# A vision tower with two mixtures of experts: gate values spread to all partitions by DMA through DRAM instead of by matmuls

## The chip, the cores and the metric

The kernel runs on one core of a Trainium2 chip. The metric is device microseconds of one execution of the whole program, which computes all 64 images; less is better.

## The reference

Each image of 3 x 224 x 224 becomes 196 patch tokens and a class token of width 128. They pass four transformer layers (attention with 8 heads, MLP of 256), a layer norm, get a second class token (198 tokens), and pass four blocks: a retention attention, a first mixture of experts, a linear attention, and a second mixture. The mixtures are what the change touches:

```
# first mixture, hidden 512; the second: hidden 256, relu, gate bias
xn = layer_norm(x, ln_g, ln_b)
probs = softmax(einsum('bsd,de->bse', xn, Wg))
top_p, top_i = top_k(probs, 2)
conf = top_p / top_p.sum(-1)
h = gelu(einsum('bsd,edh->bseh', xn, W1) + b1)
o = einsum('bseh,ehd->bsed', h, W2) + b2
combined = sum over the two chosen experts of conf * o
```

All 8 experts are computed for all tokens; a gate value (the weight of the expert, 0 if it is not chosen) multiplies each expert's output.

## The kernel before

Two images (396 token columns, `NC`) make a unit of work, held with the 128 features on the partitions. Two groups of buffers, A and B (`groups[0]`, `groups[1]`), each work on their own unit. A loop on the chip has 4 iterations; an iteration has 4 rounds, written out; in a round each group takes one unit through the whole tower. The iteration ends with a barrier of all engines, after which semaphores are cleared.

The order in which each engine runs the operations of the two groups is made ahead of time. `stream()` lists the operations of a group, each with its engine, its latency, its step and a favour from the table `TIMES`, and what it follows; `merged()` plays the two lists against each other with these numbers and a few constants (`HANDOVER`, `YIELD`, `AHEAD`) and gives `ORDER`, which every engine's program walks through. Engines wait for semaphores, and each one runs its queue strictly in order, so an instruction that waits holds all behind it, of both groups.

A mixture (`moe_ops`) goes so for each expert e: `up` matmuls (L973) into PSUM banks 0 and 1 in turn, `hid_relu` or `hid_tanh` on ScalarE (L1123), `down` matmuls (L996) into bank 2 or 3, then on VectorE `term` (L1304), which adds the bias and multiplies with the gate values in all partitions, and `acc` (L1309). The gates come from `gate` (TensorE, L965), `top` and `gates` (VectorE, L1257 to L1297). They have tokens on the partitions. To bring an expert's gates to all 128 partitions exactly, `gates` cuts the fp32 value into three bf16 parts (`G.cc`), `gateT` (L986) transposes them, `ct_read` (ScalarE, L1128) copies them to SBUF, and for each expert `spread` (L980) multiplies them with a 0/1 matrix `expertb`, whose result `spread_read` (ScalarE, L1134) copies to `G.cb`, of which there are two slots (the buffer `G.q`).

The images for the next round are loaded by SyncE: where `ORDER` comes to `gate` of the second mixture, it waits for the group's `h` and issues 12 transfers (L533), each to 16 partitions of the arena. GpSimd at the same place of the order waits for all of them (`x_in`) and runs two copies (`spread_columns`, L542), which write the columns for `conv`. GpSimd's queue holds, after these copies, the memset of B's key padding (L1356, semaphore `zeroed`), without which ScalarE's first `k_read` of the next round (L1055) does not start.

Of the kernel before, what the change touches and what calls it, by code (L numbers as in the profile page):

```python
# [16 lines left out]
ALU = mybir.AluOpType  # L17
# [23 lines left out]
LH = 4  # L41
TW = 3 * TT
# [15 lines left out]
def constants():  # L58
# [9 lines left out]

    k = np.arange(D)
    c["expert"] = np.stack([np.repeat(((k % 32 == e) & (k < 96))[:, None], D, 1) for e in range(E)], 1).astype(np.float32)  # L70
# [17 lines left out]
class Group:  # L88
# [10 lines left out]
    "attn": {"av": (0.88, 0.81, 2252.1), "exp": (0.494, 0.381, 2727.2), "o_sum": (0.379, 0.276, -2485.9),  # L99
        "o_read": (0.336, 0.215, -2385.7), "o_scale": (0.351, 0.268, -3446.6), "proj": (0.5, 0.338,  # L100
        -2231.2), "proj_add": (0.417, 0.333, -831.8), "rsum": (0.766, 0.667, 7070.3), "st": (0.58, 0.46,
        -6800.6)},
    "conv": {"conv": (2.83, 2.66, 3809.8), "conv_h": (0.362, 0.302, 1091.7)},
    "linear": {"av": (0.88, 0.81, 542.3), "decay": (1.037, 0.954, -5801.9), "floor": (0.57, 0.487, -2947.9),
        "k_scale": (0.565, 0.505, -5912.6), "norm": (0.831, 0.668, 5786.4), "o_read": (0.481, 0.381,
        -5324.9), "proj": (0.829, 0.665, -1042.1), "proj_add": (0.56, 0.483, -3857), "q_scale": (0.559,
        0.499, -4902.1), "qk": (0.932, 0.769, -6126.2), "qk_square": (0.501, 0.401, -4084.5), "rnorm":
        (1.181, 1.096, -2153.2), "st": (0.915, 0.771, 1680.9), "v": (1.037, 0.873, -5816.8), "v_read":
        (0.597, 0.497, -1742.4)},
    "ln_full": {"center": (0.847, 0.665, 554.2), "center_read": (0.891, 0.761, -9161.2), "rstd": (1.081, 0.994,  # L110
        2011.4), "scale": (0.567, 0.484, -3975.5), "stat": (0.829, 0.665, 6184.7)},
    "ln_h": {"rstd": (0.745, 0.658, 1550.3), "scale": (0.36, 0.268, -3424), "square": (0.36, 0.258, 3905.8),
        "stat": (0.5, 0.3, 11904.6)},
    "ln_z": {"rstd": (1.082, 1.112, -5626.5), "scale": (0.567, 0.484, -1445.1), "square": (0.524, 0.423,
        6663.9), "stat": (0.829, 0.665, -1754.8)},
    "mlp": {"fc1": (0.498, 0.274, 2138.3), "fc2": (0.498, 0.335, -1890.9), "fc2_add": (0.423, 0.363,
        -5296.8), "gelu": (0.743, 0.633, 8841.5)},
    "moe": {"acc": (0.57, 0.487, 5503.4), "ct_read": (0.495, 0.405, -4698.5), "down": (0.828, 0.665,
        -15400.7), "gap_exp": (0.206, 0.113, 1382.4), "gate": (0.865, 0.721, -10265.2), "gateT": (0.35,
        0.179, -2274.2), "gates": (2.551, 2.465, 3516.6), "hid_relu": (0.591, 0.475, -4229), "hid_tanh":  # L120
        (0.591, 0.473, -8135.8), "spread": (0.331, 0.167, 549.4), "spread_read": (0.501, 0.381,
        -2627.4), "term": (0.629, 0.541, -1402.2), "top": (1.343, 1.272, -2480.5), "up": (0.828, 0.665,
        -9449)},
    "moe0_out": {"affine": (0.704, 0.608, 847.3), "out_add": (0.571, 0.511, 4046), "rstd": (1.081, 0.994,
        8669.1), "scale": (0.557, 0.497, 2586.8), "square": (0.532, 0.439, 10423.3), "stat": (0.828,
# [135 lines left out]
def moe_ops(add, last, n):  # L261
# [161 lines left out]
def tower_kernel(nc, x, conv_w, pos_t, vecs, w_qk, w_v, w_v_pad, w_p, w_fc1, w_fc2, w_ret, w_lin, coef, gates, gate_b,  # L423
# [4 lines left out]
    with ExitStack() as ctx:  # L428
# [337 lines left out]
        def bank(G, k):  # L766
            return G.ps[:, k, 0:NC]
# [687 lines left out]
```

## Time and profile before

| | |
|---|---|
| median of 3 runs | 7234.03 us (7209.97 to 7239.73) |
| profiled execution, its own time | 7215.41 us |
| its span in the trace | 7213.7 us |
| TensorE, ScalarE, VectorE, GpSimd busy | 87%, 70%, 51%, 8% |
| granted TensorE clock, mean | 0.974 |
| DMA | 105.28 MB, mean 15 GB/s |

A round takes some 435 us. In the profile a line number is that of the kernel before; PE is TensorE's matmuls, DVE VectorE, ACT ScalarE, POOL GpSimd, SPq SyncE's queue of transfers. A matmul's written length includes the time in the array, so that the next may start before its end; an fp32 matmul counts as two.

### The profile page before, as it was taken

What the parts mean: (1) busy time and instruction counts of PE and PEld (TensorE: products, weight loads), DVE (VectorE), ACT (ScalarE), POOL (GpSimd) and SP (SyncE); (2) the same over time, 40 slices, a digit from 0 to 9 for tenths busy, and PEclk for the clock granted to TensorE, in tenths of its full rate; (3) what the DMA queues carried; (4) which work ended last, traced back from release to release, by engine and by line L of the source; (5) the groups of instructions that cost most, each with busy time, mean ns of one, the idle gap of its engine ahead of it and who ended that gap; (6) DMA issues with size and microseconds to landing.
All of it is one profiled execution on the core that took longest, in us unless ns stands there. A gap on an engine that the chain in (4) does not pass through costs nothing. (4 is left out here: it accounts for less than half of the span.)

```text
span 7213.7 us, 115796 instructions
## 1 busy us (share of the span) xinstructions
PE 6242.7 (87%) x41828; PEld 4024.4 (56%) x41828; DVE 3670.8 (51%) x8793; ACT 5022.7 (70%) x10740; POOL 547.2 (8%) x624
## 2 busy tenths in 40 slices
PE   3889898988889889898988988889898898988989
PEld 3555555555555555555555555555555555555554
DVE  2636446364463645546355463645635456364554
ACT  0776758677586776868658687676866768677686
POOL 1001000010000101001010010100001000010100
PEclk9999999999899999999989999999998999999999
DMA  4001020100201002020010201102010020100202
GB/s 93 1 10 20 1 29 1 18 12 1 29 1 18 12 1 29 1 28 2 8 23 1 28 2 14 16 1 29 1 19 11 1 29 1 21 9 1 29 1 29
DMA packets 115700, 105.28 MB, mean 15 GB/s; under 512 B 8004, under 2 KB 113616, under 8 KB 114480
## 3 DMA queue, kind: packets, MB, share of 16 engines
q1 hardware_dynamic: 102096, 91.13, 10.2%
q10 hardware_dynamic: 13024, 6.49, 0.4%
q8 instruction: 355, 5.82, 0.3%
q14 instruction: 225, 1.84, 0.1%
HBM read 91.10 MB, written 6.49 MB: 14 GB/s over the span
## 5 line engine op out<-in xcount | busy, mean ns | idle before, releaser
L1123 ACT ACTIVATE workB<-psB,vec 128x396 f32<-128x396 f32 x768 | 446.1, 589 | 342.0 <-PE psB L973 339.4
L1123 ACT ACTIVATE workA<-psA,vec 128x396 f32<-128x396 f32 x768 | 446.8, 590 | 338.2 <-PE psA L973 328.1
L996 PE MATMUL psA<-workA,w 128*128 128x396 f32 x1536 | 646.5, 506 | 0.0
L996 PE MATMUL psB<-workB,w 128*128 128x396 f32 x1536 | 639.2, 500 | 0.0
L1071 ACT ACTIVATE workB<-psB 99x396 f32<-99x396 f32 x1024 | 458.4, 506 | 113.9 <-PE psB L855 104.7
L1196 DVE TENSOR_REDUCE negmB<-psB 99x4 f32<-99x788 f32 x512 | 485.9, 970 | 21.0 <-PE psB L830 20.8
L1196 DVE TENSOR_REDUCE negmA<-psA 99x4 f32<-99x788 f32 x512 | 483.4, 969 | 7.9 <-PE psA L830 7.7
L1071 ACT ACTIVATE workA<-psA 99x396 f32<-99x396 f32 x1024 | 457.1, 503 | 32.0 <-PE psA L855 31.2
L973 PE MATMUL psA<-workA,w 128*128 128x396 f32 x1024 | 433.1, 507 | 33.3 <-ACT workA L1123 33.3
L973 PE MATMUL psB<-workB,w 128*128 128x396 f32 x1024 | 429.5, 504 | 30.3 <-ACT workB L1123 21.7
L996 PEld LDWEIGHTS psB<-workB,w 128*128 128x128 f32 x1536 | 285.7, 190 | 211.9 <-issue 19.2
L855 PE MATMUL psA<-q_partsA,keysA 64*99 64x198 f32 x4096 | 314.0, 271 | 101.4 <-ACT workA L1071 97.7
L996 PEld LDWEIGHTS psA<-workA,w 128*128 128x128 f32 x1536 | 281.9, 191 | 194.2 <-issue 22.0
L855 PE MATMUL psB<-q_partsB,keysB 64*99 64x198 f32 x4096 | 322.6, 277 | 68.1 <-ACT workB L1071 61.5
L1304 DVE SCALAR_TENSOR_TENSOR workB<-psB,vec,qB 128x396 f32<-128x396 f32 x224 | 140.6, 628 | 453.3 <-PE psB L996 449.7
L855 PEld LDWEIGHTS psA<-q_partsA,keysA 64*99 64x99 f32 x4096 | 232.9, 164 | 221.7 <-issue 203.7
L1029 ACT ACTIVATE workB<-hB 128x198 f32<-128x198 f32 x288 | 99.3, 365 | 358.1 <-DVE hB L1166 205.4
L855 PEld LDWEIGHTS psB<-q_partsB,keysB 64*99 64x99 f32 x4096 | 239.1, 168 | 187.5 <-issue 169.0
L1020 ACT ACT_TABLE_LOAD x264 | 338.7, 1283 | 4.7
L1304 DVE SCALAR_TENSOR_TENSOR workA<-psA,vec,qA 128x396 f32<-128x396 f32 x224 | 140.8, 628 | 318.9 <-PE psA L996 317.0
L973 PEld LDWEIGHTS psA<-workA,w 128*128 128x128 f32 x1024 | 189.2, 191 | 180.9 <-ACT workA L1123 47.5
L796 PE MATMUL psB<-workB,meanm 128*128 128x198 f32 (+1 forms) x768 | 239.9, 406 | 50.8 <-ACT workB L1029 35.1
(377 smaller groups left out, 13388.4 us busy)
## 6 DMA issues: line engine op xcount, KB each, us to landing
arenaA<-in_x SPq DMA_DIRECT2D x204, 189.0 KB, 9.6
arenaB<-in_x SPq DMA_DIRECT2D x204, 189.0 KB, 9.9
w<-in_m_w SPq DMA_DIRECT2D x2, 2048.0 KB
out<-workB ACTq DMA_DIRECT2D x16, 198.0 KB
out<-workA ACTq DMA_DIRECT2D x16, 198.0 KB
w<-in_m_w SPq DMA_DIRECT2D x2, 1024.0 KB
wqk<-in_w_qk SPq DMA_DIRECT2D x1, 1024.0 KB
fc<-in_w_fc SPq DMA_DIRECT2D x2, 512.0 KB
```

The costliest lines, as they stand in the source:

```text
L796: pe.matmul(o, meanm[:, :], G.sq[:, cols], start=True, stop=True)\
L855: mm = pe.matmul(G.ps[0:TT, (2 * i + half) % 3, kt * TOK:(kt + 1) * TOK], keys[r, 2 * grp + par, keys_of], G.q_parts[r, 2 * part + grp, b ...
L973: pe.matmul(bank(G, r % 2), w1[n][:, i, :], src[:, :], start=True, stop=True)\
L996: pe.matmul(bank(G, 2 + e % 2), w2[n][:, i, :], G.hid[:, i % 4, :], start=(f == 0), stop=(f == ft - 1)).then_inc(S["down"], 1)
L1020: act.preload_act_table_set("natural_log_exp_and_others")
L1029: act.activation(G.sq[:, cols], (G.h if kind == "ln_h" else G.z)[:, cols], ACT.Square).then_inc(S["sq"], 1)
L1071: act.activation(G.ring[0:TT, i % RING, :], G.ps[0:TT, i % 3, 0:2 * TOK], ACT.Exp, scale=HD ** -0.5).then_inc(S["exp"], 1)
L1123: act.activation(G.hid[:, i % 4, :], bank(G, r % 2), ACT.Gelu_apprx_tanh if n == 0 else ACT.Relu, bias=v("m0_b1" if n == 0 else "m1_b1", i ...
L1196: dve.tensor_reduce(G.negm[:, h0:h0 + 3:2, b, :], src, X, ALU.max, negate=True).then_inc(S["max"], 1)
L1304: dve.scalar_tensor_tensor(out=G.acc if i == 0 else G.sq, in0=bank(G, 2 + i % 2), scalar=v("m0_b2" if n == 0 else "m1_b2", i), in1=G.cb[:, ...
```

## The change

`expertb`, the three bf16 parts, the spread matmuls and their reads go. `gates` ends with the fp32 sum; `gateT` transposes it as fp32 to 8 partitions, `ct_read` copies it to `G.ct` (8 x 396). SyncE then stores it to a DRAM tensor `gate_rows` (`rows_out`) and, having waited for that store, loads row e to all 128 partitions (`cb_load`) into one of four slots (two in `G.q`, two new ones). Loads 0 to 3 follow the store at once; load e + 3 waits for term e - 1. In the second mixture each of the loads 0 to 5 is followed by two of the 12 image transfers. SyncE has a place in the planner now. All of `TIMES` and the constants are new, so rows move everywhere. Core of the diff:

```diff
@@ moe_ops
-    ring, hid, down, term = [], [], [], []
-    def bank_free():
-        return ring[-2:-1]
+    hid, down, term = [], [], []
...
-            u = add("pe", "up", m, last, *bank_free())
+            u = add("pe", "up", m, last, *hid[-2:-1])
             hid.append(add("act", up_name, m, u, *([down[m - 4]] if m >= 4 else [])))
-            ring.append(hid[-1])
             if m >= 2:
                 fill_down(m - 2)
             if m == 1:
                 ct = add("act", "ct_read", 0, add("pe", "gateT", 0, parts))
-        c = add("pe", "spread", e, ct, *bank_free())
-        cb.append(add("act", "spread_read", e, c, *([term[e - 2]] if e >= 2 else [])))
-        ring.append(cb[-1])
+                ct = add("sp", "rows_out", 0, ct)
+                for k in range(SLOTS):
+                    cb.append(add("sp", "cb_load" if n == 0 else "cb_load_x", k, ct))
+        if e + 1 >= 2 and e + SLOTS - 1 < E:
+            cb.append(add("sp", "cb_load" if n == 0 else "cb_load_x", e + SLOTS - 1, term[e - 1]))
@@ TIMES, moe (all other rows of the table change too)
-        0.179, -2274.2), "gates": (2.551, 2.465, 3516.6), "hid_relu": (0.591, 0.475, -4229), "hid_tanh":
-        (0.591, 0.473, -8135.8), "spread": (0.331, 0.167, 549.4), "spread_read": (0.501, 0.381,
...
+        0.473, -8310.3), "rows_out": (2.1, 0.5, 556.1), "cb_load": (2.6, 0.5, -1682), "cb_load_x": (2.6,
+        3, 1032.4), "term": (0.628, 0.545, -1546.5), "top": (1.349, 1.262, -2935.3), "up": (0.828,
@@ constants of the merge
-YIELD = 0.043
-AHEAD = -28.3
-LOAD_COUNTS = 0.083
+YIELD = 0.157
+AHEAD = -10.4
+LOAD_COUNTS = 0.091
@@ tensors
+        gate_rows = nc.dram_tensor("gate_rows", [NG, E, NC], F32).ap()
-            G.cb = G.q
+            more = sb(f"gate_rows{t}", [D, SLOTS - 2, NC])
+            G.cb = [G.q[:, 0], G.q[:, 1], *(more[:, k] for k in range(SLOTS - 2))]
-            G.ct = sb(f"ct{t}", [D, NC], BF16)
+            G.ct = sb(f"ct{t}", [E, NC])
@@ tensor: spread gone, gateT
-                                mm = pe.matmul(G.ps[:, 3, u * TT:(u + 1) * TT], G.cc[:, u, :],
-                                               identb[0:TT, 0:TT], start=True, stop=True)
+                                mm = pe.transpose(G.ps[0:E, 3, u * TT:(u + 1) * TT], G.lg[:, 2, u, :], ident[0:TT, 0:TT])
@@ vector: gates, term
-                            link(dve.tensor_tensor(gt, c1, c2, ALU.add))
-                            p1, p2, p3 = (G.cc[:, :, 32 * k:32 * k + E] for k in range(3))
-                            link(dve.tensor_copy(p1, gt))
-                            link(dve.tensor_tensor(r2, gt, p1, ALU.subtract))
-                            dve.tensor_copy(p2, r2).then_inc(S["mid"], 1)
-                            dve.wait_ge(S["mid"], at["mid"] + 1)
-                            dve.tensor_tensor(p3, r2, p2, ALU.subtract).then_inc(S["parts"], 1)
+                            dve.tensor_tensor(gt, c1, c2, ALU.add).then_inc(S["parts"], 1)
-                            dve.wait_ge(S["up_read"], at["up_read"] + (i + 1) * (ft + 1))
+                            rows = f"cb_in{i % SLOTS}"
+                            dve.wait_ge(S[rows], at[rows] + 16 * (i // SLOTS + 1))
@@ sync
-                    for g, (_, op, _, _, _, _, n, rnd, counts) in ORDER:
-                        if op == "gate" and n == 1:
-                            sp.wait_ge(groups[g].s["h"], counts["h"])
-                            load_images(sp, groups[g], (it * (NG * ROUNDS) + (rnd + 1) * NG + g) % (BATCH // NB))
+                    for g, (engine, op, i, _, _, _, n, rnd, counts) in ORDER:
+                        if engine != "sp":
+                            continue
+                        G, S = groups[g], groups[g].s
+                        at = {name: counts.get(name, 0) for name in NAMES}
+                        if op == "rows_out":
+                            sp.wait_ge(S["gateT"], at["gateT"] + 1)
+                            sp.dma_start(gate_rows[g], G.ct[:, :]).then_inc(S["gate_rows"], 16)
+                            continue
+                        sp.wait_ge(S["gate_rows"], at["gate_rows"] + 16)
+                        if i >= SLOTS:
+                            sp.wait_ge(S["term"], at["term"] + i - SLOTS + 1)
+                        sp.dma_start(G.cb[i % SLOTS], gate_rows[g, i:i + 1, :].to_broadcast([D, NC])).then_inc(S[f"cb_in{i % SLOTS}"], 16)
+                        if n == 1:
+                            sp.wait_ge(S["h"], at["h"])
+                            load_images(sp, G, (it * (NG * ROUNDS) + (rnd + 1) * NG + g) % (BATCH // NB), PIECES[2 * i:2 * i + 2])
```

Where the order stands at the places that matter. SyncE's queue at A's second mixture in the first round, before (the twelve image transfers of A; `ISA` sets an address and carries the wait):

```order
L533 ISA [waits h_A]
L533 DMA arenaA_49<-in_x 16x14x216
L533 ISA
L533 DMA arenaA_49<-in_x 16x14x216
L533 ISA
```

The same place in the changed kernel:

```order
L1354 DMA gate_rows<-ctA 8x396 [waits gateT_A,h_B]
L1359 DMA qA<-gate_rows 128x396 [waits gate_rows_A]
L530 ISA [waits h_A]
L530 DMA arenaA_49<-in_x 16x14x216
L530 ISA
L530 DMA arenaA_49<-in_x 16x14x216
L1359 DMA qA<-gate_rows 128x396 [waits gate_rows_A]
L530 ISA [waits h_A]
```

The image transfers of A, which waited for h alone, now follow the store of the gate rows and one row load in front of each pair.

ScalarE at the start of B's next round, changed kernel (L1107 is A's hidden read, L1032 and L1040 are B's reads of q and k; `zeroed_B` is signalled by GpSimd's memset of B's keys):

```order
L1107 ACTIVATE workA<-psA,vec 128x396 [waits down_A,up_psum_A]
L1032 ACTIVATE q_partsB<-psB,qk_alt,halves 128x396 [waits qk_psum_B] x2
L1040 ACTIVATE keysB<-psB,qk_alt,halves 128x2x197 [waits qk_psum_B,zeroed_B]
L1040 ACTIVATE keysB<-psB,qk_alt,halves 128x2x197 [waits qk_psum_B] x3
L1107 ACTIVATE workA<-psA,vec 128x396 [waits down_A,up_psum_A]
L1046 ACTIVATE vaB<-psB 99x32x16 [waits v_psum_B]
L1107 ACTIVATE workA<-psA,vec 128x396 [waits down_A,up_psum_A] x8
```

Seven of A's sixteen hidden reads stand ahead of B's first key read there and nine behind it; before, the read had six ahead of it and ten behind.

GpSimd at the same place, changed kernel:

```order
L539 COPY spareA<-arenaA 96x1568 [waits x_in_A,columns_B]
L539 COPY arenaA<-arenaA 96x1568 [waits columns_A]
L1328 MEMSET keysB 128x16 [waits conv_psum_B,columns_A]
L1335 TENSOR_SCALAR workB<-keysB,halves,qk_alt 128x2x197 [waits k_B,out_done_B]
```

These four stand in the same order in the kernel before: the memset of B's keys comes after A's two copies.

## Rows read from the trace of the kernel before

**Rows 1.** The page: span, busy time and instructions of each engine.
```profile
span 7213.7 us, 115796 instructions
...
PE 6242.7 (87%) x41828; PEld 4024.4 (56%) x41828; DVE 3670.8 (51%) x8793; ACT 5022.7 (70%) x10740; POOL 547.2 (8%) x624
```
**Rows 2.** Windows: stretch, PE, PEld, DVE, ACT, POOL busy, clock, DMA share, GB/s.
```profile
868.00:930.00 62.00, 60.26 (x195) 33.92 (x194) 15.30 (x47) 39.02 (x66) 0.00 (x0) 1.00 0.00 1
975.00:1016.00 41.00, 37.55 (x182) 20.71 (x182) 22.78 (x64) 23.63 (x47) 6.00 (x2) 1.00 0.61 64
```
**Rows 3.** Groups of instructions: busy, mean ns, idle before (group A's).
```profile
L1134 ACT ACTIVATE qA<-psA 128x396 f32<-128x396 f32 x256 | 127.8, 499 | 88.7 <-PE psA L980 88.7
...
L980 PE MATMUL psA<-ctA,expertb 128*128 128x396 bf16 x256 | 84.9, 332 | 9.5 <-ACT ctA L1128 9.5
```
**Rows 4.** Timeline of TensorE in a first mixture: start us, length us.
```profile
887.82 0.33 PE L980 MATMUL psB<-ctB,expertb 128*128 128x396 bf16 x1
887.99 0.83 PE L996 MATMUL psA<-workA,w 128*128 128x396 f32 x2
```
**Rows 5.** Waits: who for whom, us in total, times, longest.
```profile
PE psB L973 <- ACT workB L1123: 36.0, 52, 2.5
...
PE psA L980 <- ACT ctA L1128: 9.5, 16, 0.6
```
**Rows 6.** Timeline of SyncE's queue: the image issues of three second mixtures.
```profile
964.43 6.09 SPq L533 DMA_DIRECT2D arenaB<-in_x  x12
1003.04 6.29 SPq L533 DMA_DIRECT2D arenaA<-in_x  x12
...
1872.91 6.81 SPq L533 DMA_DIRECT2D arenaA<-in_x  x12
```
**Rows 7.** Timeline of all engines, A's second mixture beside B's next round.
```profile
1014.77 0.50 ACT L1128 ACTIVATE ctA<-psA 128x396 bf16<-128x396 f32 x1 [1.01 <-PE psA L986]
...
1018.64 2.82 PE L787 MATMUL psB<-spareB,cw 96*128 96x196 f32 x16
1018.84 0.63 DVE L1304 SCALAR_TENSOR_TENSOR q_bfA<-psA,vec,qA 128x396 f32<-128x396 f32 x1 [2.11 <-PE psA L996]
...
1024.75 2.87 POOL L542 COPY spareA<-arenaA 96x1568 f32<-96x1568 f32 x1 [32.50 <-DMA arenaA<-in_x]
...
1027.65 0.63 DVE L1304 SCALAR_TENSOR_TENSOR workA<-psA,vec,qA 128x396 f32<-128x396 f32 x1 [0.65 <-PE psA L996]
...
1028.32 2.66 DVE L1309 TENSOR_TENSOR q_bfA<-q_bfA,workA 128x396 f32<-128x396 f32 x1
...
1030.61 0.13 POOL L1356 MEMSET keysB<- 128x16 f32 x1
1030.77 2.39 ACT L1055 ACTIVATE keysB<-psB,qk_alt,halves 128x394 fp32r<-128x394 f32 x4 [0.94 <-POOL keysB L1356]
```
**Rows 8.** Timeline of VectorE: the gates' sum and the last part.
```profile
1012.53 0.19 DVE L1290 TENSOR_TENSOR lgA<-lgA 99x32 f32<-99x32 f32 x1
...
1013.42 0.19 DVE L1297 TENSOR_TENSOR ccA<-lgA,ccA 99x32 bf16<-99x32 f32 x1
```
**Rows 9.** Line L533: us from issue to landing; timeline: the last output store.
```profile
DMA to landing us min/median/max: 3.6/9.8/16.8
...
7209.59 0.30 ACTq L1145 DMA_DIRECT2D out<-workA  x1
```
**Rows 10.** Windows: twelve image pieces in flight; setup loads with the masks.
```profile
1003.00:1024.70 21.70, 20.94 (x94) 14.44 (x93) 10.69 (x41) 10.55 (x22) 0.00 (x0) 1.00 1.05 117
...
28.00:31.00 3.00, 0.00 (x0) 0.00 (x0) 0.00 (x0) 0.00 (x0) 0.00 (x0) 1.00 1.04 366
```
**Rows 11.** Timeline: B's first mixture, the ct read and the first term.
```profile
861.67 0.50 ACT L1128 ACTIVATE ctB<-psB 128x396 bf16<-128x396 f32 x1
...
868.23 0.63 DVE L1304 SCALAR_TENSOR_TENSOR q_bfB<-psB,vec,qB 128x396 f32<-128x396 f32 x1 [5.25 <-PE psB L996]
```
**Rows 12.** Timeline of VectorE: A's last term in an iteration's last round.
```profile
1908.26 0.63 DVE L1304 SCALAR_TENSOR_TENSOR workA<-psA,vec,qA 128x396 f32<-128x396 f32 x1 [0.26 <-PE psA L996]
```

More of the change, by code:

```diff
@@ L41 @@
 LH = 4
+SLOTS = 4
 TW = 3 * TT
@@ L110 @@
[L110 to L115, printed above, removed]
@@ L320, in signals @@
                    "h": 1},
-        "moe": {"gate_psum": 1, "logit": 1, "top": U, "topi": U, "gap": 1, "egap": 1, "g": 9, "mid": 1, "parts": 1,
-                "gateT_psum": 1, "gateT": 1, "up_psum": E * (ft + 1), "up_read": E * (ft + 1), "down": E * ft,
+        "moe": {"gate_psum": 1, "logit": 1, "top": U, "topi": U, "gap": 1, "egap": 1, "g": 6, "parts": 1, "gate_rows": 16, **{f"cb_in{k}": 16 * E // SLOTS for k in range(SLOTS)},
+                "gateT_psum": 1, "gateT": 1, "up_psum": E * ft, "up_read": E * ft, "down": E * ft,
                 "term": E, "acc": E - 1},
@@ L524, in tower_kernel, with load_images @@
         s_load, s_fold, s_ps, s_const = sem("load"), sem("fold"), sem("fold_psum"), sem("const")
-        def load_images(eng, G, i):
-            for b in range(NB):
-                for half in range(2):
-                    for c in range(CH):
-                        p = (half * CH + c) * PATCH
-                        src = x[i * NB + b, c].rearrange("(y r) w -> r y w", r=PATCH)
-                        eng.dma_start(G.x[p:p + PATCH, b, :, 0:XW], src[:, :, half * HALF:half * HALF + XW]).then_inc(G.x_in, 16)
+        PIECES = [(b, half, c) for b in range(NB) for half in range(2) for c in range(CH)]
+        def load_images(eng, G, i, pieces=PIECES):
+            for b, half, c in pieces:
+                p = (half * CH + c) * PATCH
+                src = x[i * NB + b, c].rearrange("(y r) w -> r y w", r=PATCH)
+                eng.dma_start(G.x[p:p + PATCH, b, :, 0:XW], src[:, :, half * HALF:half * HALF + XW]).then_inc(G.x_in, 16)
         XWAIT = NB * 2 * CH * 16
@@ L588, in _ @@
                     pool.memset(G.mt[:, :, :, :], 0.0)
-                    pool.memset(G.cc[:, :, :], 0.0)
                 pool.memset(eps[:, 0:1], EPS)
@@ L968, in _ @@
                         elif op == "up":
[L970 to L980 removed]
+                            if i >= 2:
+                                pe.wait_ge(S["up_read"], at["up_read"] + i - 1)
+                            pe.matmul(bank(G, i % 2), w1[n][:, i, :], src[:, :], start=True, stop=True)\
                                 .then_inc(S["up_psum"], 1)
@@ L1275, in link @@
                                 dve.wait_ge(S["g"], at["g"] + done[0])
-                            gt, c1, c2, r1, r2 = (G.lg[:, k] for k in range(2, 7))
+                            gt, c1, c2, r1 = (G.lg[:, k] for k in range(2, 6))
                             egap, total, wa, wb = (G.sc[:, k, :, 0:1] for k in range(1, 5))
```

114 lines of the change are left out of this document (49 added, 65 removed).

## The prediction

> **What bounds the kernel now.** I read the page first: TensorE is busy 87% of the span and ScalarE 70%, with VectorE at 51% [rows 1]. Then the windows by stage. In the first mixture of experts TensorE is busy 60.26 of 62 us, in the second one 37.55 of 41 [rows 2]; what TensorE does there is on the path, and what ScalarE and VectorE do lies beside it. The clock column shows 1.00 in both, the full level, so no term below rests on the clock. Then the timeline of the one place where the four queues meet: the second mixture of group A, under which group B starts its next round. The reader is to see there that SyncE issues A's twelve image transfers as soon as A's h is ready, and that GpSimd's copies of these images end just when B needs GpSimd [rows 6, 7]. That meeting is tight before the change. It is where the change costs.
>
> **What is removed.** (a) 512 spread matmuls on TensorE (256 a group) [rows 3]. One is written as 331 ns long, but the next matmul starts 0.17 us after it (887.82 to 887.99) [rows 4]: 512 x 0.17 = 87 us of TensorE. 32 of them lie in the last round's second mixture of group A (8 x 4 iterations), which I price by itself below; the other 480 are 82 us. At about 97% TensorE-bound that is 80 us saved. (b) 512 ScalarE reads of 0.50 us [rows 3]. They lie beside matmuls; what shows on TensorE of this chain is the spreads' wait for the ct read, 9.5 us in each group [rows 5]. The new code asks for the transposed gates only at the second expert's down matmul, so I take half of the 19 us, 10 us, as saved. Bounds: nothing, and every wait of TensorE that a less loaded ScalarE could shorten: 36.0 us on hidden reads in group B [rows 5], as much in A, and the rest of the ct waits, with what surrounds them some 90 us more. (c) The four small VectorE operations of the parts: the sum of the gates starts at 1012.53, the last part ends at 1013.61 [rows 8]. About 0.9 us less on the chain to the transposed gates, used below. (d) The loads and casts of setup that go are one 512 KB transfer beside 6 MB of others: nothing.
>
> **What is added.** For each mixture and group one store of 8 rows to DRAM, and eight loads, each one row of 1,584 B spread to 128 partitions (203 KB), all on SyncE's queue, behind each other, for both groups. The trace has no such transfer, so I bound it. The store: an output store of 198 KB is issued at 7209.59 and the span ends at 7213.7, so 4.1 us is the upper end [rows 1, 9]. The shortest image load takes 3.6 us, of which 1.8 us is moving, so 1.8 us is the lower end [rows 9]. I take 2.5 us. A row load: twelve image pieces of 194 KB take 21.7 us, 1.81 each, at 117 GB/s [rows 7, 10], which gives 203 KB 1.9 us; setup transfers, whose queue holds the two masks with rows of just 1,584 B over 99 partitions, move at 366 GB/s, which gives 0.55 us [rows 10]. It is nearest to the masks, since an image piece writes 16 partitions only: I take 0.6 us of transfer, plus landing. The Trainium skill, page "SBUF — State Buffer", section "Door 1: The DMA port swizzle", says the same of the two: DMA rate depends on how many ports the partitions reach, with 104 GB/s measured for partitions 0 to 15 and 328 for all 128; the rate of this trace for image pieces agrees.
>
> **The first mixtures.** B's ct read ends at 862.17 and its first term starts at 868.23 [rows 11]. 6.1 us hold store plus first load (2.5 + about 2.5). No cost; if both were at their upper ends, 2 us x 32. Later loads have three experts of lead, at 6.8 us each: hidden.
>
> **The images, which is the decisive part.** Before, SyncE waited only for h. Now the two image pieces of each step stand behind a row load, which waits for the store, which waits for the ct read; the order of SyncE shows it. From A's h (first issue at 1003.04 [rows 6]) the ct read ends at 1015.27 [rows 7], 12.2 us later. Less 0.9 us of parts, plus 0.2 us of hand-over, plus 2.5 us of store: the first load is issued 14.0 us after h. From the first image issue to GpSimd's first copy 21.7 us went by (1003.04 to 1024.75), with the DMA engines full all the time (share 1.05) [rows 6, 7, 10]. Six row loads now stand in the same queue ahead of the last image pieces (pieces 10 and 11 go with load 5): 6 x 0.6 = 3.6 us. Load 4 and 5 also wait for terms 0 and 1 of A, which come at 1018.84 and 1027.65 [rows 7]; the queue is full until about 1034, so they add nothing. Sum from h to the first copy: 14.0 + 21.7 + 3.6 = 39.3 us, against 21.7 us.
>
> So A's copies come 17.6 us later. They take 5.9 us, and behind them in GpSimd's order stands the memset of B's keys, which ran at 1030.61, right after them [rows 7]. ScalarE's first read of B's keys started at 1030.77; it had then been idle for 0.94 us, so it was ready for it at about 1029.8 [rows 7]. The new order of ScalarE leaves this read where it was, seven hidden reads of A ahead of it and nine behind it. There is no cover: ScalarE waits for GpSimd, A's nine reads wait behind ScalarE, TensorE's ups and downs of A wait for them, and VectorE waits for B's keys. TensorE has some two matmuls left to do. So I put the whole 17.6 us on the path. There are 3 such meetings in an iteration (in the fourth round the loop ends) and 4 iterations: 12 x 17.6 = 211 us. What it would cost less: 1.5 us of TensorE work ahead of the wait, and a VectorE add of 2.66 us under the copies [rows 7] that no longer costs its 2 us.
>
> One weighing. The trace says 21.7 us for the twelve pieces. The Trainium skill, page "DMA: Bandwidth & Descriptors", section "Anatomy of one DMA", fits a transfer as about 2.0 us plus its bytes over 436 GB/s. That would bring 2.3 MB in 7.3 us, 14.4 us sooner than the row, and the meeting would cost 3 us instead of 17.6 (the sum would be near 7200); the row decides, and the fit is for transfers to all partitions. B's own columns have time: its images would be in at 964.43 + 39.3 = 1003.7, copied at 1009.6, and its conv starts at 1018.64 [rows 6, 7].
>
> **The end of an iteration.** In the last round A's second mixture runs alone, and its terms are set by the queue, where a row load with two image pieces takes 0.6 + 3.6 us. The last load lands at 1872.91 + 14.0 + 21.7 + 8 x 0.6 = 1913.4, and the last term stood at 1908.26 [rows 6, 12]: 5 us later. The copies (1912 to 1918) then meet the last VectorE adds, which read two SBUF tiles; such an add took 2.66 us under the copies, not 0.57 [rows 7]; with the last adds in series I add 4 us. 4 x 9 = 36 us.
>
> **The merge made anew** moves rows by small amounts everywhere; I book it at 0, with 30 us to both sides in the range.
>
> **Sum,** against the profiled execution's own time (7215.4, span 7213.7): 7215 - 80 - 10 + 211 + 36 = 7372. The median of the runs shown is 7234, 0.3% above that execution, so I say **7375 us**, 1.9% above the median. About 0.5% is what a measurement of this kernel can tell from no change.
>
> **Rivals.**
> R1, row loads as slow per byte as images: 1.9 us each. For it: nothing in the trace reads one row 128 times. Against it: the masks' rate. Then 6 x 1.3 = 7.8 us more at each meeting, 94 us, and 10.4 us at each end, 42 us: 7508 us.
> R2, the relief of ScalarE is worth more than I book: the 90 us bounded above. For it: ScalarE is 70% busy, and those waits are real. Against it: TensorE is 97% busy in the first mixtures, and most hidden reads wait for TensorE, not the reverse. Then 7282 us.
> R3, faster: the meeting does not cost. The place is the memset of B's keys; it decides in favour if A's copies end by 1029.8. After the store that leaves 7 us for 3.5 MB of images and rows, or B's conv must start some 18 us later beside A's gates; the order shows one hidden read more ahead of it, no more. If one of these holds, only the savings are left: 7215 - 90 = 7125 us. The fit of the Trainium skill's page "DMA: Bandwidth & Descriptors" (above) points this way.
> R4, the change does not do what it says: the loads come too late for terms in the first mixtures, and the freed TensorE time turns into waits. Then the 80 us are not saved: 7452 us.
>
> **How the numbers follow.** Forecast 0.62, R1 0.12, R2 0.09, R3 0.08, R4 0.06, anything that cancels 0.03. The range reaches from R2's side to R1's: with the whole of R2 (7282), the store at its lower end (12 x 0.7 = 8 us), the work ahead of the wait (18 us) and nothing lost at the copies of the last round (16 us), 7240; with R1, 7508, and a little of the store, 7520. Outside are R3 and the upper ends together. Faster by over 0.5%: R3 and a little, 0.09. Within 0.5%: 0.04. Slower: 0.87.
>
> **What the changed profile would show.** Right: GpSimd's copies of A starting 39 us after SyncE could send the images, not 22, and ending some 18 us after B's key read could start; ScalarE waiting some 17 us for that memset; TensorE's busy share down to about 84%; row loads landing in 2 to 3 us when alone; no wait of terms for rows in the first mixture. Wrong: if the twelve pieces behind the row loads land in under 10 us, if the key read of B comes without a wait, or if terms of the first mixture wait for rows.

## The result, and the profile after

| | before | after |
|---|---|---|
| median, us | 7222.0 (7208.64 to 7239.73) | 7415.38 (7405.34 to 7422.67) |
| span of the profiled execution | 7213.7 | 7403.7 |
| granted TensorE clock, mean | 0.974 | 0.957 |

The changed kernel takes 1.0267 times as long, with a 95% interval of 1.024 to 1.0294: 193 us more by the medians. The page of the profile after, span and busy time of each engine:

```profile
span 7403.7 us, 113956 instructions
...
PE 6212.7 (84%) x41316; PEld 4014.0 (54%) x41316; DVE 3654.8 (49%) x8536; ACT 4758.3 (64%) x10220; POOL 544.4 (7%) x622
```

Beside [rows 1]: TensorE lost the 512 spreads and ScalarE 264 us of reads. Both do less, and both are busy for a smaller share of a longer span. So time went into waits. Which waits are new is in the view of waits (who for whom, us in total, times, longest):

```profile
PE psB L824 <- ACT vaB L1046: 199.8, 56, 19.2
...
ACT keysB L1040 <- POOL keysB L1328: 187.9, 12, 19.2
...
DVE workB L1276 <- DMA qB<-gate_rows: 46.6, 22, 3.4
DVE workA L1276 <- DMA qA<-gate_rows: 33.8, 10, 4.1
DVE workA L1276 <- DMA gate_rowsA<-gate_rows: 28.4, 11, 3.8
DVE q_bfB L1276 <- DMA qB<-gate_rows: 18.4, 15, 1.7
...
```

ScalarE waits 12 times, 15.7 us each (11.8 to 19.2), for GpSimd's memset of B's keys (L1328). In the kernel before, whose memset is L1356, it waited in only 4 of the 12 places, 1.7 us in all; the place of [rows 7], with 0.94 us, is the longest of them:

```profile
ACT keysB L1055 <- POOL keysB L1356: 1.7, 4, 0.9
```

TensorE's wait for `vaB`, in the first line of the view of after, is the same stall seen one step later, so the two are not added. The last four lines of the view of after are terms (L1276) that wait for their gate rows; with two small ones left out it is 130 us in all. That wait is new too.

The timeline shows one such meeting, A's second mixture beside B's next round. VectorE's last add into A's `h` first, then SyncE's queue (start, length):

```profile
553.69 0.56 DVE L1310 TENSOR_TENSOR hA<-hA,psA 128x396 f32<-128x396 f32 x1
...
565.03 0.29 SPq L1354 DMA_DIRECT2D gate_rows<-ctA  x1
566.43 0.33 SPq L1359 DMA_DIRECT2D qA<-gate_rows  x1
...
573.27 2.00 SPq L530 DMA_DIRECT2D arenaA<-in_x  x2
583.75 0.35 SPq L1359 DMA_DIRECT2D qA<-gate_rows  x1
584.29 0.82 SPq L530 DMA_DIRECT2D arenaA<-in_x  x2
```

GpSimd and ScalarE in the same stretch:

```profile
596.75 2.80 POOL L539 COPY spareA<-arenaA 96x1568 f32<-96x1568 f32 x1 [25.94 <-DMA arenaA<-in_x]
599.62 2.80 POOL L539 COPY arenaA<-arenaA 96x1568 f32<-96x1568 f32 x1
602.48 0.13 POOL L1328 MEMSET keysB<- 128x16 f32 x1
...
602.64 2.39 ACT L1040 ACTIVATE keysB<-psB,qk_alt,halves 128x394 fp32r<-128x394 f32 x4 [16.26 <-POOL keysB L1328]
```

A's h is ready at 554.25. The store leaves at 565.03 and the first row load 1.4 us behind it. GpSimd's first copy starts 30.3 us after that load. The memset stands behind both copies, and ScalarE reads 0.16 us after it, having been idle for 16.26 us. Windows of these stretches (us, busy time of PE, PEld, DVE, ACT, POOL, granted clock, DMA share, GB/s):

```profile
566.40:596.70 30.30, 20.54 (x82) 14.19 (x80) 9.69 (x14) 6.17 (x13) 4.36 (x2) 0.87 0.98 124
584.30:596.70 12.40, 5.57 (x23) 3.20 (x21) 1.38 (x3) 1.35 (x2) 0.00 (x0) 0.83 0.93 118
597.00:602.60 5.60, 0.00 (x0) 0.00 (x0) 0.00 (x0) 0.00 (x0) 5.48 (x3) 0.50 0.00 0
606.00:610.00 4.00, 3.85 (x10) 2.14 (x10) 2.57 (x5) 0.80 (x3) 0.15 (x1) 0.57 0.17 51
610.00:615.00 5.00, 5.00 (x26) 2.34 (x25) 4.15 (x6) 1.46 (x3) 0.00 (x0) 1.00 0.14 44
439.00:444.00 5.00, 5.00 (x17) 2.86 (x16) 1.20 (x2) 2.04 (x5) 0.00 (x0) 1.00 0.72 194
868.00:930.00 62.00, 60.70 (x191) 34.54 (x190) 15.16 (x44) 36.85 (x59) 0.00 (x0) 1.00 0.17 48
```

In the first, six row loads and twelve image pieces (1.2 + 2.3 = 3.5 MB) move with the DMA engines full, at 124 GB/s, near the images' own 117 in [rows 10]. In the second TensorE is busy 5.57 of 12.4 us. In the third it is idle and the granted clock is 0.50, the lower of its two levels (1.2 GHz). In the fourth it works again, still at 0.57, and from 610 at 1.00. The matmuls show it, a pair before the stall and the same kind of pair behind it:

```profile
583.51 0.83 PE L981 MATMUL psA<-workA,w 128*128 128x396 f32 x2
606.15 0.65 PE L824 MATMUL psB<-keysB,q_partsB 64*99 64x198 f32 x4 [16.29 <-ACT vaB L1046]
606.73 1.69 PE L981 MATMUL psA<-workA,w 128*128 128x396 f32 x2
```

Such a pair takes 0.83 us before and 1.69 us behind it. The window at 439 is row loads without images: 194 GB/s at a share of 0.72. The last window answers to the first of [rows 2]: in the first mixture nothing waits for the rows; no term of any first mixture has a DMA as its releaser.

The end of an iteration, VectorE, A's terms in the last round, which run alone:

```profile
1919.28 0.62 DVE L1276 SCALAR_TENSOR_TENSOR q_bfA<-psA,vec,qA 128x396 f32<-128x396 f32 x1
...
1934.10 0.63 DVE L1276 SCALAR_TENSOR_TENSOR workA<-psA,vec,gate_rowsA 128x396 f32<-128x396 f32 x1 [3.59 <-DMA gate_rowsA<-gate_rows]
1938.96 0.63 DVE L1276 SCALAR_TENSOR_TENSOR workA<-psA,vec,qA 128x396 f32<-128x396 f32 x1 [3.62 <-DMA qA<-gate_rows]
...
1947.81 2.12 DVE L1281 TENSOR_TENSOR q_bfA<-q_bfA,workA 128x396 f32<-128x396 f32 x1
1950.07 0.63 DVE L1276 SCALAR_TENSOR_TENSOR workA<-psA,vec,gate_rowsA 128x396 f32<-128x396 f32 x1
1950.73 2.31 DVE L1281 TENSOR_TENSOR q_bfA<-q_bfA,workA 128x396 f32<-128x396 f32 x1
1953.07 0.57 DVE L1313 TENSOR_TENSOR hA<-hA,q_bfA 128x396 f32<-128x396 f32 x1
```

The eight terms take 30.8 us from the first to the last; terms 2 to 5 wait for the queue and come some 4.9 us apart. In the kernel before they take 19.6 us (the last is [rows 12]). The two adds (L1281) take 2.12 and 2.31 us instead of 0.57: GpSimd's copies of A run beside them, from 1946.7 on. From A's h to its last add, which ends here at 1953.64, the last-round mixtures take 51.3, 51.8, 51.2 and 46.9 us in the four iterations, against 37.4 each in the kernel before: 51 us more in all.

### The profile page after: what moved, and what is told of

The parts are those of the page before. It is cut to its first block and busy times, and to the rows that moved or that the text cites. A ratio compares the mean times of both kernels' runs of the same rounds, so it can differ in the third digit from the quotient of the medians.

```text
span 7403.7 us, 113956 instructions
## 1 busy us (share of the span) xinstructions
PE 6212.7 (84%) x41316; PEld 4014.0 (54%) x41316; DVE 3654.8 (49%) x8536; ACT 4758.3 (64%) x10220; POOL 544.4 (7%) x622
## 5 line engine op out<-in xcount | busy, mean ns | idle before, releaser
L1107 ACT ACTIVATE workA<-psA,vec 128x396 f32<-128x396 f32 x768 | 446.5, 591 | 589.9 <-PE psA L966 587.3
L1107 ACT ACTIVATE workB<-psB,vec 128x396 f32<-128x396 f32 x768 | 443.8, 589 | 422.0 <-PE psB L966 418.9
L981 PE MATMUL psA<-workA,w 128*128 128x396 f32 x1536 | 669.7, 522 | 20.4 <-DVE workA L1276 20.4
L981 PE MATMUL psB<-workB,w 128*128 128x396 f32 x1536 | 634.3, 502 | 0.0
L966 PE MATMUL psA<-workA,w 128*128 128x396 f32 x1024 | 431.8, 506 | 15.3 <-ACT workA L1107 15.3
L824 PE MATMUL psB<-keysB,q_partsB 64*99 64x198 f32 x2048 | 227.6, 299 | 251.9 <-ACT vaB L1046 199.8
L981 PEld LDWEIGHTS psA<-workA,w 128*128 128x128 f32 x1536 | 292.6, 197 | 237.4 <-issue 37.1
L981 PEld LDWEIGHTS psB<-workB,w 128*128 128x128 f32 x1536 | 288.3, 191 | 216.2 <-issue 11.9
L824 PEld LDWEIGHTS psB<-keysB,q_partsB 64*99 64x99 f32 x2048 | 140.7, 168 | 399.3 <-issue 398.5
L539 POOL COPY spareB<-arenaB 96x1568 f32<-96x1568 f32 x17 | 48.8, 2872 | 3422.5 <-DMA arenaB<-in_x 3422.5
## 6 DMA issues: line engine op xcount, KB each, us to landing
arenaA<-in_x SPq DMA_DIRECT2D x204, 189.0 KB, 11.8
```

The source lines that it names most:

```text
L539: pool.tensor_copy(G.x_cols[b], src.rearrange("p s j -> p j s")).then_inc(G.columns, 1)
L824: mm = pe.matmul(G.ps[0:TT, 2 * par + half, qt * TOK:(qt + 1) * TOK], G.q_parts[r, grp, b * TOK + qt * TT:b * TOK + (qt + 1) * TT], G.k_hi ...
L966: pe.matmul(bank(G, i % 2), w1[n][:, i, :], src[:, :], start=True, stop=True)\
L981: pe.matmul(bank(G, 2 + e % 2), w2[n][:, i, :], G.hid[:, i % 4, :], start=(f == 0), stop=(f == ft - 1)).then_inc(S["down"], 1)
L1107: act.activation(G.hid[:, i % 4, :], bank(G, i % 2), ACT.Gelu_apprx_tanh if n == 0 else ACT.Relu, bias=v("m0_b1" if n == 0 else "m1_b1", i ...
```

## The experiments

Two theories stood against each other. **Theory 1**, that of the prediction: A's images are late, GpSimd's copies of them hold up the memset of B's keys, and that is the loss. **Theory 2**: the loss lies elsewhere, in the rows that come late or in the new order. All ratios are to the kernel before, timed on the same chip.

**1. The memset ahead of the copies.** GpSimd's copies of A's columns move behind the memset of B's keys and the four operations that follow it; the images are as late as before. `e1_memset_first`:

```diff
+                    later = []
@@ gpsimd, behind B's k_fix
+                            if later and i == 3:
+                                spread_columns(pool, *later.pop())
@@ gpsimd, gate of the second mixture
-                            spread_columns(pool, G, XWAIT * (rnd + 1), NB * rnd)
+                            if g == 0 and rnd < ROUNDS - 1:
+                                later.append((G, XWAIT * (rnd + 1), NB * rnd))
+                            else:
+                                spread_columns(pool, G, XWAIT * (rnd + 1), NB * rnd)
```

> The changed kernel with one thing moved: GpSimd copies A's image columns after B's memset and key fixes instead of before them. Theory 1 (B's key read waits for A's late images): ScalarE's wait for the memset, 188 us in 12 places in the changed kernel, falls to under 15 us, and the time falls by 130 to 190 us, to 7225 to 7285 us. Theory 2 (the loss is spread over the new order, the row loads and the terms that wait for them): the wait goes but comes back elsewhere, 7340 us or more.

7240.84 us, ratio 1.0032 (1.0013 to 1.0051). GpSimd of this run at the same place:

```profile
583.20 0.13 POOL L1328 MEMSET keysB<- 128x16 f32 x1 [11.20 <-PE psB L781]
...
595.12 2.83 POOL L539 COPY spareA<-arenaA 96x1568 f32<-96x1568 f32 x1 [2.69 <-DMA arenaA<-in_x]
```

A's images are as late as in the changed kernel (595.12 against 596.75), the memset no longer waits for them, and ScalarE's wait for it is gone from the view. 175 us come back, where the removed wait was 188 us, 186 more than in the kernel before: almost one to one. The order on GpSimd alone makes the late images expensive.

**2. The same edit in the kernel before.** `e11_before_memset_first`, the diff above.

> The kernel before, with GpSimd's order of e1 (B's memset and key fixes ahead of A's copies). In the kernel before ScalarE's wait for that memset was 0.94 us or so at each of 12 places, and a VectorE add under the copies lost 2 us: 7185 to 7225 us, between 0.5% faster and no change. A rival that held the copies themselves to be the cost would see 7100 us or less.

7217.64 us, ratio 1.0 (0.9983 to 1.0018). Where the images are early the order on GpSimd is worth nothing, so run 1 did not gain from something that the kernel before lacks as well.

**3. The images late, in the kernel before.** `e3_before_images_late`:

```diff
                             sp.wait_ge(groups[g].s["h"], counts["h"])
+                            sp.wait_ge(groups[g].s["gateT"], counts["gateT"] + 1)
```

> The kernel before with one wait more: SyncE sends a group's images only once the transposed gates are in SBUF, some 12 us later. No row loads. Theory 1: A's copies and B's memset come 12 us later in 12 places, of which 11 us show: 7222 + 130 = 7350 us (7320 to 7370). Theory 2: the lateness is absorbed, under 7260 us.

7400.52 us, ratio 1.0241 (1.0218 to 1.0263). The wait in its view:

```profile
ACT keysB L1055 <- POOL keysB L1356: 141.6, 12, 13.4
```

The new wait is 140 us (141.6 less 1.7), near the 130 expected, but the time grew by 178 and lies 30 us above the expected range. The other 38 us are not in this wait. From A's h to its last add the last-round mixtures take 160.4 us over four iterations, against 149.7: 11 us. And TensorE is busy for 6284.3 us against 6242.7 [rows 1] with the same 41828 matmuls, 42 us more, while the mean clock fell from 0.974 to 0.962. Together that is more than the 38 us, as the two overlap and not all of TensorE's time is on the path; how they share the 38 was not measured apart. So one wait on SyncE, with nothing else of the change, brings a kernel to about the changed one's time.

**4. No rows at all.** `e12_no_rows` is run 1 without the store, the row loads and the terms' wait for them; the images leave at h. It leaves out the gates: the terms multiply with what stands in the slots (the new ones are cleared at the start).

```diff
@@ vector, term
-                            rows = f"cb_in{i % SLOTS}"
-                            dve.wait_ge(S[rows], at[rows] + 16 * (i // SLOTS + 1))
@@ sync
+                        if op == "gate" and n == 1:
+                            sp.wait_ge(groups[g].s["h"], counts["h"])
+                            load_images(...)
```

> As e1, and the store and the row loads are left out, with the terms' wait for them, so that each expert's output is multiplied with whatever is in the slot instead of its gates; images are sent when h is ready. It shows what removing spreads, parts and reads is worth in this order if their replacement were free. My sum booked 90 us of savings: 7110 to 7160 us. Rival: the savings were never there, because the new order or ScalarE's and TensorE's other work fills the time: 7190 us or more.

7110.2 us, ratio 0.9864 (0.9845 to 0.9883). That is what is saved when nothing is given back: 110 us less than the 7220 of before. Runs 1 and 4 cut the way from before to after into three steps: -110 saved, +131 for the rows and the images' lateness without a meeting (7241 less 7110), +175 for the meeting (7415 less 7241). That they add up to about the measured 193 us follows from how they are taken and proves nothing. What the 131 us are is open in part. From A's h to its last add the last-round mixtures take 197.4 us in run 1 and 138.2 in run 4, 59 us more over the four iterations. The other 72 us are in the mixtures that run beside the other group; there TensorE's busy time tells something too, 6205.5 us against 6170.7 with the same 41316 matmuls. Terms wait 132 us for rows in run 1, but that this is near 131 does not show that they are the same: run 9 has more of this wait and less time.

**5. What a row load costs in the queue.** `e4_half_rows` loads the rows to 64 partitions instead of 128; it leaves out the gates of the upper 64 features.

```diff
-  sp.dma_start(G.cb[i % SLOTS], gate_rows[g, i:i + 1, :].to_broadcast([D, NC]))...
+  sp.dma_start(G.cb[i % SLOTS][0:64], gate_rows[g, i:i + 1, :].to_broadcast([D // 2, NC]))...
```

> The changed kernel with every row load cut to 64 partitions (0.1 MB in place of 0.2 MB); the terms still read 128, so the output leaves out the gates of the upper 64 features. Theory 1: a row load takes about 1.6 us of the queue that it shares with the images (six of them and twelve pieces move at 124 GB/s), so half of it gives 0.8 us x 6 = 4.8 us back: from A's first row load to the first copy of its columns 25.5 us in place of 30.3, ScalarE's wait for the memset of B's keys 11 us each in place of 15.7, and the time 12 x 4.8 + some 10 at the ends shorter: 7330 to 7370. Rival (0.6 us a row load, as the prediction took it): 28.5 us to the first copy, 7385 to 7410.

7368.7 us, ratio 1.0212 (1.0194 to 1.0229), 47 us less than the changed kernel and just inside the range expected by theory 1. SyncE's first load of A and GpSimd's copy in its timeline:

```profile
570.36 0.44 SPq L1361 DMA_DIRECT2D qA<-gate_rows  x1
...
595.20 2.79 POOL L540 COPY spareA<-arenaA 96x1568 f32<-96x1568 f32 x1 [28.62 <-DMA arenaA<-in_x]
```

24.8 us, against 30.3: half of six row loads is 5.5 us, so a whole one is 1.8 us in this queue. By the bytes at 124 GB/s it is 1.6 us, and by the time that six of them add to the twelve pieces (30.3 less the 21.7 us of [rows 10]) 1.4 us. All three are far from the 0.6 that the sum took. The expected wait of 11 us was missed: ScalarE waits 162.5 us, 13.5 each. In this round the copy starts only 1.6 us earlier than in the changed kernel, because the loads began 3.9 us later; why they did was not followed up. Terms waited 48 us for rows in place of 130.

**6. The images first.** `e7_images_first` sends all twelve pieces at h, ahead of store and rows, with GpSimd's order unchanged.

```diff
                         if op == "rows_out":
+                            if n == 1:
+                                sp.wait_ge(S["h"], at["h"])
+                                load_images(...)
@@ behind the row load
-                            sp.wait_ge(S["h"], at["h"])
-                            load_images(..., PIECES[2 * i:2 * i + 2])
```

> The changed kernel, with all twelve image transfers of a unit issued as soon as h is ready, ahead of the store and the row loads in the same queue; GpSimd's order as in the changed kernel. Theory 1 (late images are the loss): ScalarE's wait for the memset falls from 188 us to under 30 us. The first row now lands behind the images, some 8 us after its term could start, in 32 second mixtures, partly covered by the other group: 7250 to 7340 us. Theory 2: row loads in the queue are the loss wherever they stand, 7380 us or more.

7287.22 us, ratio 1.011 (1.009 to 1.013). The meeting is gone, and what took its place is in its waits:

```profile
DVE q_bfA L1276 <- DMA qA<-gate_rows: 148.5, 16, 10.3
DVE q_bfB L1276 <- DMA qB<-gate_rows: 113.7, 16, 8.7
```

Now row 0 lies behind twelve pieces: the first term of each second mixture waits 9.3 us in A and 7.1 us in B. In its timeline the store of A leaves at 566.90 and the first row load only at 576.94, so the store too, 12.4 KB, stands 10 us behind the pieces.

**7. Images first and memset first together.** `e9_first_both` has both edits.

> The changed kernel with all twelve pieces of the images at h, ahead of the store and the rows (as in the run with the images first), and A's copies on GpSimd behind B's memset (as in the run with the memset first). Theory 1: with the images first no meeting is left, so the second edit adds nothing: 7265 to 7305, and terms wait 230 to 290 us for their rows, since row 0 lies behind twelve pieces. Rival (the meeting was only shortened by the images first): 7200 to 7250.

7304.88 us, ratio 1.0117 (1.0087 to 1.0147), the same as run 6 within the intervals. With the meeting gone the second edit has nothing to give.

**8. The images on ScalarE's queue.** `e10_images_act_queue` is run 1 with the pieces issued by ScalarE behind `gap_exp`, so that SyncE's queue holds rows alone.

```diff
                             act.activation(G.sc[:, 1, :, 0], G.sc[:, 0, :, 0], ACT.Exp).then_inc(S["egap"], 1)
+                            if n == 1:
+                                act.wait_ge(S["h"], at["h"])
+                                load_images(act, G, ...)
```

> As e1 (GpSimd's copies of A behind B's memset and key fixes), and the images are issued by ScalarE's queue right after the gate's exponential, so that row loads no longer stand behind image pieces; it costs ScalarE twelve issues, some 5 us, for each unit. If the row loads' place in SyncE's queue still costs (terms that wait for rows, 130 us in the changed kernel), those waits fall under 60 us and the time to 7180 to 7225 us. If it costs nothing, the time stays with e1 or rises by the issues: 7235 to 7330 us.

7537.42 us, ratio 1.045 (1.043 to 1.047): both expectations missed, by 200 us. ScalarE's timeline, then SyncE's, and the waits:

```profile
520.75 6.06 ACTq L530 DMA_DIRECT2D arenaB<-in_x  x12
526.86 1.07 ACT L1110 ACTIVATE workB<-psB,vec 128x396 f32<-128x396 f32 x2 [6.08 <-issue]
...
583.26 0.29 SPq L1361 DMA_DIRECT2D gate_rows<-ctA  x1
594.90 0.80 SPq L1366 DMA_DIRECT2D qA<-gate_rows  x2
...
ACT workB L1110 <- issue: 100.2, 16, 7.1
ACT workA L1110 <- issue: 98.3, 16, 6.8
...
DVE q_bfA L1279 <- DMA qA<-gate_rows: 156.2, 16, 11.7
DVE q_bfB L1279 <- DMA qB<-gate_rows: 120.2, 16, 9.1
```

Two things, neither of them in the expectations. Issuing twelve transfers holds ScalarE for 6 us, 32 times, 199 us, at the head of a mixture where TensorE waits for its hidden reads. And row 0 still waits behind the images (276 us), though it is on another queue: SyncE's queue holds nothing but store and rows, and still the first row load is issued 11.6 us behind the store, against 1.4 us in the changed kernel. Against run 7, whose images also leave ahead of the store, on SyncE but right at h and so some 7 us earlier, it is 232 us slower; the issues are at most 199 of that. The Trainium skill, page "DMA: Bandwidth & Descriptors", section "Rules for kernel authors", says that spreading transfers over engines does not help bandwidth, since all use the same 16 DMA engines; the 11.6 us and the 276 us here agree.

**9. A split.** `e13_split` is run 1 with eight pieces at h, in the 10.5 us in which SyncE has nothing to send, and four behind rows 0 and 1.

```diff
                         if op == "rows_out":
+                            if n == 1:
+                                sp.wait_ge(S["h"], at["h"])
+                                load_images(..., PIECES[:8])
@@ behind the row load
-                            sp.wait_ge(S["h"], at["h"])
-                            load_images(..., PIECES[2 * i:2 * i + 2])
+                            load_images(..., PIECES[8 + 2 * i:10 + 2 * i])
```

> The changed kernel with A's copies behind B's memset, and eight of the twelve pieces sent at h, in the stretch in which the queue is empty until the store of the gates (14 us), and the other four behind rows 0 and 1. Theory 1: the 130 us between the run with the memset first (7241) and the run without rows (7110) are terms that wait for rows behind pieces, so a queue with fewer pieces between the rows gives part of it back: 7150 to 7215, terms waiting under 100 us for rows. Rival (the landing of a row and its store, not the pieces, make the terms wait, or row 0 is late behind eight pieces): 7230 to 7290.

7163.79 us, ratio 0.9923 (0.9908 to 0.9939): faster than the kernel before and the changed one. SyncE and the waits of this run:

```profile
552.18 4.28 SPq L530 DMA_DIRECT2D arenaA<-in_x  x8
562.72 0.29 SPq L1361 DMA_DIRECT2D gate_rows<-ctA  x1
567.22 0.35 SPq L1366 DMA_DIRECT2D qA<-gate_rows  x1
...
DVE q_bfA L1276 <- DMA qA<-gate_rows: 70.8, 16, 5.2
DVE workB L1276 <- DMA qB<-gate_rows: 31.0, 16, 2.4
DVE q_bfB L1276 <- DMA qB<-gate_rows: 26.1, 16, 2.6
DVE workA L1276 <- DMA qA<-gate_rows: 25.9, 11, 4.8
...
```

The time was as expected, the count of waits was not: terms wait 158 us for rows, more than the 132 of run 1, not under 100. They wait at terms 0 and 1, and a little at term 2. So the sum of this wait is no price. What got shorter is A's last round, where nothing runs beside the mixture: from its h to its last add 158.1 us over four iterations, against 197.4 in run 1 and 201.2 in the changed kernel. That is 39 of the 77 us by which this run is below run 1. The other 38 us lie in the mixtures that run beside the other group: from h to last add A's other twelve take 636 us against 685, and B's sixteen 825 against 873; these stretches overlap, so their parts of the 38 us stay open.

**10. The split alone.** `e14_split_only` is run 9 with GpSimd's order as the change has it.

> The changed kernel with the images alone sent in the split way (eight pieces at h, four behind rows 0 and 1), and GpSimd's order left as the change has it. Theory 1: A's last pieces are issued 14 us earlier than in the changed kernel (570.5 in the split run against 585.2), so the copies end about 585; ScalarE's read of B's keys starts near 581 there, so a meeting of about 4 us is left in 12 rounds: 7190 to 7235. Rival (the images land before B's memset is due, no meeting): 7150 to 7185, as the split run with GpSimd's other order.

7219.18 us, ratio 0.9998 (0.9986 to 1.001). GpSimd in its timeline:

```profile
581.18 2.81 POOL L539 COPY arenaA<-arenaA 96x1568 f32<-96x1568 f32 x1
584.06 0.13 POOL L1328 MEMSET keysB<- 128x16 f32 x1
```

A small meeting is left: ScalarE's wait for the memset is 60.9 us over 12, 5.1 each, and the run is 55 us slower than run 9. Again wait and time agree. Against the changed kernel the earlier images alone give back 196 us (7415 to 7219): the wait for the memset is 127 us shorter, and A's last-round mixtures, from h to last add, are 42 us shorter (159.4 against 201.2). GpSimd's order gives the further 55.

**11 and 12. The orders exchanged.** `e5_before_new_merge` merges the kernel before with the new table and constants, `e6_after_old_merge` the changed one with the old.

```diff
@@ run 11 (run 12 the other way round), and TIMES likewise
-YIELD = 0.043
-AHEAD = -28.3
-LOAD_COUNTS = 0.083
+YIELD = 0.157
+AHEAD = -10.4
+LOAD_COUNTS = 0.091
```

> The kernel before, with matmuls, parts and reads as they were, but merged with the times and constants of the changed kernel. Theory 1: the merge is worth little, within 0.6% of before (7180 to 7265 us). Theory 2: the new order itself costs, 7300 us or more.

> The changed kernel, merged with the old times and constants for all operations that both have (rows and loads keep their new ones). Theory 1: the meeting stays, so it is within 50 us of the changed kernel, 7370 to 7470 us, and ScalarE's wait for the memset is again 150 to 230 us. Theory 2: the loss goes with the new merge, 7300 us or less.

7462.34 us (ratio 1.0327, 1.0304 to 1.035) and 8060.97 us (ratio 1.1167, 1.1134 to 1.1199). Both were missed, and both are poor evidence: a table made for one list of operations gives a bad order for the other, in which other waits appear. They show that the changed kernel is far slower with the old table and constants, and nothing on what the new order is worth by itself.

Images issued by GpSimd were not tried.

## Why the prediction was right, and where its terms were off

The forecast was 7375 us in 7240 to 7520, and slower at 0.87; 7415 us was measured. The mechanism is the one forecast: run 1 removes it with nothing else changed and gets 175 us back. That the number came within 40 us is luck in part: the row load was priced far too low, and a relief at the meeting, terms that wait for rows and a slower clock were not booked.

- **Savings, 90 us:** run 4 gives 110, for spreads, reads, parts and the new merge together; how they share it was not measured. R2's 90 us more for ScalarE are not there, nor is R4's loss in the first mixtures: no term there waits for rows.
- **The store, 2.5 us:** 1.4 us (565.03 to 566.43). Too high by 1.1.
- **A row load, 0.6 us of queue:** this step failed. It is 1.4 to 1.8 us (run 5), near R1's 1.9. The 366 GB/s of the setup, to which I put it nearest, is the rate of a stretch of setup loads in which the image pieces only begin; the queue of row loads and image pieces moves at 124 GB/s, near the pieces' own 117. Without pieces row loads do move faster, but at 194 GB/s that is still 1.0 us each. With 1.6 us in it my own sum would have been about 7476 (1.0 us more for 12 x 6 loads at the meetings and 4 x 8 at the ends). The question was not what the row load looks like but what it shares the queue with.
- **The fit of the Trainium skill**, page "DMA: Bandwidth & Descriptors", section "Anatomy of one DMA", which the prediction weighed and R3 leaned on, would have the twelve pieces in within 7.3 us. The section gives it for a transfer that GpSimd issues, and here SyncE issues them. 21.7 us passed in the kernel before and 30.3 us with the six row loads between them. The Trainium skill's page "SBUF — State Buffer", section "Door 1: The DMA port swizzle", with its 104 GB/s for partitions 0 to 15, is the nearer one to the 124 GB/s of the mixed queue.
- **The meeting, 12 x 17.6 = 211 us:** 12 x 15.7 = 188, of which 1.7 were there before; 175 us of time. The whole way from h is longer than I had, and still the stall is shorter. From h to the first copy it is 596.75 - 554.25 = 42.5 us in the meeting shown (36.2 to 45.9 in the twelve, mean 41.9), not 39.3. ScalarE's read of B's keys was ready at 602.64 - 16.26 = 586.4, which is 32.1 us after h (29.6 to 34.4, mean 32.1), against 27.0 in every meeting before. This relief of 5 us was not booked: what runs ahead of the read came later as well, one hidden read of A more stands there (seven against six, not "where it was"), and why the rest came later stays open. The two errors nearly cancel, by luck.
- **Loads 4 and 5 wait for terms, no cost:** term 1 came at 583.04, and pieces 10 and 11 were issued at 584.29, 11 us behind the pair before. The DMA share was 0.93 from then to the first copy, so the queue had work, as said.
- **The end of an iteration, 4 x 9 = 36 us:** from h to the last add it is 51 us more over four iterations, so the term was too small by 15. Between the first and the last term it is 35 us (113.3 against 78.4). The reasons given hold: the queue sets the pace (the waits of 3.6 us above), and the late copies lengthen the last adds.
- **Missing: terms that wait for rows.** In the second mixtures they wait 130 us. 63 us of it are the last rounds of A, in the term above. The other 68 us are B's terms, up to 3.4 us at a time; I had looked for such waits in the first mixtures alone.
- **The merge, 0:** stays open. The savings of run 4 hold it and ScalarE's relief together, at 20 us beyond the 90. Run 3 has the stall in the old order, so the stall needs no new merge.
- **The clock,** on which no term rested, did not stay at its full level. It was 1.00 in the comparable stretch before [rows 10]. In the changed kernel TensorE is idle for 16.3 us, the clock is 0.50 at the end of it, and the matmuls of the next 3.4 us take about twice as long. That is some 1.7 us a meeting, 20 us in twelve, an estimate from this one. The mean fell from 0.974 to 0.957, and A's down matmuls (L981) are 522 ns each, in the kernel before 506. Part of this is inside the 175 us of run 1; no run isolates it.
- **The signs named:** the key read waits, the pieces are late, TensorE's share is 84%, no term of a first mixture waits for rows. One missed: row loads without images beside them land in 3.0 to 5.0 us (issues from 438.3 to 440.2), not 2 to 3.

By the runs the sum is 7222 - 110 + 175 + 59 = 7346, with 59 for the last rounds (run 1 against run 4). For the 70 us to the measured time there are two candidates, B's terms that wait (up to 68) and TensorE's slower matmuls (busy 35 us longer in run 1 than in run 4); they overlap, and no run tells them apart.

## What to carry to other kernels

A transfer that is put ahead of another one on a queue moves the second one's arrival, and the cost is read at that one's last reader: here a memset of 0.13 us, two engines away. Ask what stands behind the late arrival in each engine's order and needs nothing of it; moving that ahead gave 175 us here, as much as the change had lost there. And use the time in which a queue waits for its first result: eight of twelve pieces sent into it, with that memset moved, made the change 0.8% faster than the kernel before in place of 2.7% slower; without the memset moved it came to the time of the kernel before.

## What the runs showed of the hardware

- A load of one row to 128 partitions (203 KB) moves at 194 GB/s among its like, at a DMA share of 0.72; a queue of such loads between pieces that write 16 partitions each moves at 124 GB/s, at a share of 0.98.
- A store of 12.4 KB to DRAM and its semaphore take 1.4 us with an empty queue, 4.5 us behind eight image pieces (562.72 to 567.22, run 9) and 10 us behind twelve (run 6). With the twelve on ScalarE's queue it is 11.6 us (583.26 to 594.90, run 8).
- Issuing twelve transfers takes ScalarE 6.06 us, in which it does nothing else (run 8), about as long as SyncE took in [rows 6].
- The granted clock was 0.50 from 597.0 to 602.6, in which TensorE did nothing, 0.57 from 606 to 610, when it worked again, and 1.00 from 610 to 615. A pair of fp32 matmuls took 1.69 us at 606.73 and 0.83 us at 583.51.
